# Deformable convolution and covariance attention: second normalisation, Newton ends and result split rearranged

**Trace summary.** One profiled execution on the slowest core, in us unless ns is written; L12 is line 12 of the kernel. 1 busy time (PEld: TensorE's weight loads), 2 busy tenths in 40 slices (PEclk: granted clock), 3 DMA queues, 4 the chain that ended last, 5 costly groups with the idle time before them and its releaser, 6 DMA issues.

```text
span 97.2 us, 2361 instructions
## 1 busy us (share of the span) xinstructions
PE 82.7 (85%) x873; PEld 58.1 (60%) x873; DVE 77.8 (80%) x263; ACT 64.7 (67%) x142; POOL 17.2 (18%) x41
## 2 busy tenths in 40 slices
PE   5986999999999999999980499999899999898200
PEld 4774655555555455555650299999789888776200
DVE  6659859999997999999999999999945459764410
ACT  2337289998869899878799898259122347784440
POOL 7965997000000000000000571000000000000000
PEclk9999999999999999999999957999999999999555
DMA  2584652989988586494030005000000000000066
GB/s 54 189 268 140 170 140 55 189 271 240 217 241 188 145 181 180 104 253 155 0 121 3 0 0 172 0 0 0 0 0 7 0 3 7 0 0 7 0 249 236
DMA packets 5483, 10.18 MB, mean 105 GB/s; under 512 B 1216, under 2 KB 2272, under 8 KB 5472
## 3 DMA queue, kind: packets, MB, share of 16 engines
q1 hardware_dynamic: 4784, 9.29, 34.5%
q0 software_dynamic: 528, 0.45, 1.8%
q10 hardware_dynamic: 160, 0.30, 0.9%
HBM read 1.92 MB, written 5.14 MB: 73 GB/s over the span
## 4 chain that ended last, share of the span: by engine, by line
PE 37%; DVE 37%; ACT 9%; issue 8%; DMA 3%; ACTq 1%; DVEq 0%
PE ps L708 20%; PE ps L845 5%; DVE rows_at_x L983 5%; PE ps L786 4%; ACT relu_out L615 4%; DVE rows_at_x L998 3%; DMA x_pairs<-in_x_dram 3%; PE ps L752 3%; DVE row_difference L978 3%; DVE sampled L1042 3%; DVE rows_at_x L992 3%; DVE rows_at_x L1004 2%; DVE neighbour_row L994 2%; DVE rows_at_x L1007 2%; DVE largest_abs_offset L972 2%
## 5 line engine op out<-in xcount | busy, mean ns | idle before, releaser
L708 PE MATMUL ps<-gmap,w_off_taps 128*64 128x288 f32 (+1 forms) x384 | 38.3, 414 | 0.8 <-DVE w_off_taps L952 0.8
L708 PEld LDWEIGHTS ps<-gmap,w_off_taps 128*64 128x64 f32 (+1 forms) x384 | 19.7, 133 | 18.5 <-issue 6.1
L498 ACT COPY rows_at_x<-x_differences 128x864 f32<-128x864 f32 x8 | 7.3, 916 | 2.8 <-DVE x_differences L960 2.4
L445 POOL DMA_INDIRECT slot_offset<-offset_scratch,gather_rows x1 | 2.1, 2064 | 38.1 <-DVE gather_rows L1063 38.1
L509 ACT ACTIVATE positive_offsets<-ps 128x576 f32<-128x576 f32 x8 | 5.2, 652 | 4.2 <-PE ps L708 4.2
L983 DVE COPY_PREDICATED rows_at_x<-positive_offsets,x_differences 128x864 f32<-128x864 int32 x6 | 7.1, 1180 | 0.2 <-ACT positive_offsets L509 0.2
L742 PE MATMUL ps<-ident,x_pairs 128*96 128x128 f32 x48 | 7.1, 324 | 0.0
L742 PEld LDWEIGHTS ps<-ident,x_pairs 128*96 128x96 f32 x48 | 6.9, 203 | 0.2 <-issue 0.2
L491 ACT ACTIVATE gmap<-x_pairs,gn_shift,gn_rstd 64x576 f32<-64x576 f32 x8 | 7.0, 871 | 0.1
L523 ACT ACTIVATE abs_offsets<-offsets 128x576 f32<-128x576 f32 x8 | 6.6, 823 | 0.2
L624 ACT ACTIVATE x<-ps,gn_mean_var 128x288 f32<-128x288 f32 x8 | 3.8, 501 | 3.8 <-PE ps L802 3.8
(11 more groups left out here) (211 smaller groups left out, 170.5 us busy)
## 6 DMA issues: line engine op xcount, KB each, us to landing
offset_scratch<-offsets SPq DMA_DIRECT2D x8, 288.0 KB, 3.3
hmap<-gmap SPq DMA_DIRECT2D x16, 98.0 KB, 2.7
gmap_scratch<-gmap SPq DMA_DIRECT2D x8, 196.0 KB, 3.3
gmap<-gmap SPq DMA_DIRECT2D x7, 189.0 KB, 3.3
x_pairs<-in_x_dram SPq DMA_DIRECT2D x4, 288.0 KB, 3.3
out_dram<-result SPq DMA_DIRECT2D x4, 288.0 KB, 2.6
w_off_natural<-in_L_conv_w_off_dram ACTq DMA_DIRECT2D x2, 144.0 KB, 3.7
w_natural<-in_L_conv_w_dram POOLq DMA_DIRECT2D x4, 2.0 KB, 2.4
```

Source lines behind the costliest of these rows:

```text
L498: nc.scalar.copy(rows3(hrow[:, par]), windows(dx[:, par, 0:HH, 0:W], 3, MC - 1)).then_inc(left_ok, 1)
L708: return mm(ps[out, 2 * par + chunk, 0:Q], wt[rows, slot, out], conv_window(gmap[rows, b], at, NP), start=start, stop=stop)
```

**Old kernel.**

| | us |
|---|---|
| median of 3 runs | 100.13 |
| lowest, highest | 99.56, 100.26 |
| the profiled execution, its time | 99.38 |
| the profiled execution, its span | 97.2 |
| PE busy | 82.7 (85% of the span) |
| DVE busy | 77.8 (80%) |
| ACT busy | 64.7 (67%) |
| POOL busy | 17.2 (18%) |

**Task.**

```
x = x + L0(gn(x))        # deformable 3x3 sampling, batch norm, relu, 1x1 conv
g = gn(x)                # group norm: 32 groups of 2 channels
cov  = covariance of the 64 channels of g over the 576 places, per image
Y, Z = cov / trace(cov), I
5 times:  T = 1.5 I - 0.5 Z Y;  Y = Y T;  Z = T Z
v    = column mean of  Y * sqrt(trace(cov))
a    = sigmoid(w2 relu(w1 v + b1) + b2)
out  = x + a * g
```

**Patch.** It has seven parts. (a) ScalarE makes `mom` with two instructions beside VectorE's line 1167. (b) VectorE copies groups 0, 1 and 3, ScalarE 2, 4 and 5. (c) Covariance 3 moves to bank 6, so that the diagonals of the first three pairs can be read while TensorE works on the fourth; the fourth has a fused multiply and sum; ScalarE copies the covariances to SBUF. (d) The trace has a product of its own, and the rows come in two products of 128 columns in two banks, one for each two pairs; the trace is no longer copied, and `rtr` times the reciprocal is one small instruction. (e) The eight fillers around natural(0) to natural(5) go. (f) natural(6) moves behind the first Newton round, the last vectors wait pair by pair, the third transpose of natural(7) moves behind line 871, and its copy on ScalarE comes behind the relu of the hidden layer; w2's product is made by halves so that one sigmoid over 128 x 4 does. (g) Result 3 is made half by VectorE, half by ScalarE.

```diff
@@ -175,15 +175,15 @@
         ps = ctx.enter_context(nc.psum_tensor("ps", [P, 8, BANK], f32))
         pstat = ps[:, 4, :]
-        NS_BANK = (2, 6, 7, 3)
+        NS_BANK = (2, 7, 6, 3)
         Q_DVE, Q_ACT = (0, 2), (1, 3)
         XT_BANK = (0, 1, 2, 3, 5, 6)
-        XT_ACT = (1, 3, 5)
+        XT_ACT = (2, 4, 5)
         NAT_BANK = (5, 0, 1)
         pcov = ps[:, 7, 0:T * C].rearrange("p (t c) -> p t c", c=C)
-        prow = ps[:, 3, 0:T * C].rearrange("p (t c) -> p t c", c=C)
-        ptrace = ps[:, 3, T * C:T * C + T]
+        ptrace = pstat[:, 60:60 + T]
+        ROW_BANK = (2, 3)
         places = pstat[:, 224:224 + Q]
         x_in = [sem(f"x_tile_in_{t}") for t in range(T)]
...
@@ -333,6 +339,18 @@
             return ps[:, NS_BANK[t], 0:1 + C]
+        def cov_of(t):
+
+            return pcov[:, t] if t < T - 1 else ps[:, 6, 0:C]
+
+        def row_pair(k):
+
+            return ps[:, ROW_BANK[k], 0:2 * C]
+
+        def row_of(t):
+
+            return row_pair(t // 2)[:, C * (t % 2):C * (t % 2) + C]
+
         def rows(ap):
             return ap.rearrange("p (r k) -> p r k", k=W)
@@ -391,10 +409,11 @@
             save_map(B - 1)
             for b in range(B - 2, B):
                 save_offsets(b)
-            for k in range(T // 2):
-                for engine, ts in enumerate((OUT_DVE, OUT_ACT)):
-                    sp.wait_ge(yo_ok[engine], k + 1)
-                    sp.dma_start(out_pair[:, ts[k], :], yot[:, ts[k], :]).then_inc(out_done, 16)
+            for engine, count, t in ((0, 1, 0), (1, 1, 1), (0, 2, 2), (0, 3, 3)):
+                sp.wait_ge(yo_ok[engine], count)
+                if t == T - 1:
+                    sp.wait_ge(yo_ok[1], 2)
+                sp.dma_start(out_pair[:, t, :], yot[:, t, :]).then_inc(out_done, 16)
             sp.wait_ge(gmap_saved, 16 * B)
             sp.wait_ge(off_saved, 16 * B)
             sp.wait_ge(out_done, 16 * T)
@@ -606,6 +625,10 @@
             nc.scalar.activation(stent[:], stent[:], ACT.Relu, bias=1.0, scale=-1.0).then_inc(tents_ok, 1)
             center_x(3)
             sum_of_squares(1, STATS, B)
+            act.wait_ge(sums_ok, 2)
+            for k in range(2):
+                nc.scalar.activation(mom[:, k:k + 1], sums[:, 1, k:k + 1], ACT.Identity,
+                                     bias=sums[:, 0, k:k + 1]).then_inc(mom_ok, 1)
             act.wait_ge(bn_v, 1)
             nc.scalar.activation(bnv[:, 0:1], bnv[:, 0:1], ACT.Sqrt, bias=eps[:], scale=-1.0).then_inc(bn_sd, 1)
@@ -624,14 +647,17 @@
                 nc.scalar.activation(x1[:, j], ps[:, NAT_BANK[j % 3], 0:Q], ACT.Identity,
                                      bias=mv1[:, j // 2, 0:1]).then_inc(nat_ok, 1)
-            for j in range(2):
-                copy_natural(j)
+            act.wait_ge(products_ok, 1)
+            nc.scalar.copy(covs[:, 0:T - 1], pcov[:, 0:T - 1]).then_inc(cov_ok, 1)
+            act.wait_ge(products_ok, 2)
+            nc.scalar.copy(covs[:, T - 1], cov_of(T - 1)).then_inc(cov_ok, 1)
+            copy_natural(0)
             act.wait_ge(gn2_vps, 1)
             nc.scalar.activation(sd3[:], pstat[:, 48:48 + T], ACT.Sqrt, bias=eps[:], scale=0.5).then_inc(gn2_sd, 1)
-            for j in range(2, 4):
+            for j in range(1, 4):
                 copy_natural(j)
             act.wait_ge(rtr_ok, 1)
-            nc.scalar.activation(snorm[:], tr[:], ACT.Sqrt, scale=1.0 / PIX).then_inc(sn_ok, 1)
+            nc.scalar.activation(snorm[:], ptrace, ACT.Sqrt, scale=1.0 / PIX).then_inc(sn_ok, 1)
             nc.scalar.preload_act_table(ACT.Sigmoid)
             for k in range(ITERS - 1):
                 for n, t in enumerate(Q_ACT):
@@ -645,19 +671,17 @@
                         nc.scalar.copy(S[:, t], level(t)[:, 1:1 + C]).then_inc(s_ok, 1)
                 if k in (1, 2):
                     copy_natural(3 + k)
-            for j in range(6, B):
-                copy_natural(j)
+            copy_natural(6)
             act.wait_ge(hid_ps, 1)
             nc.scalar.activation(hd[:], pstat[0:HID, 256:256 + B].rearrange("p (a n) -> p a n", a=2), ACT.Relu,
                                  bias=b1s[:]).then_inc(hid_ok, 1)
+            copy_natural(7)
             act.wait_ge(att_ps, 1)
-            for par in range(2):
-                h = slice(C * par, C * par + C)
-                last = nc.scalar.activation(att[h], pstat[h, 320 + T * par:320 + T * par + T], ACT.Sigmoid, bias=b2s[h])
-            last.then_inc(att_ok, 1)
+            nc.scalar.activation(att[:], pstat[:, 320:320 + T], ACT.Sigmoid, bias=b2s[:]).then_inc(att_ok, 1)
             act.wait_ge(out_scale_ok, 1)
-            for t in OUT_ACT:
-                nc.scalar.activation(yot[:, t], x1t[:, t], ACT.Identity, bias=c1[:, t:t + 1],
+            act.wait_ge(nat_ok, B)
+            for y, x_now, t in ((yot[:, 1], x1t[:, 1], 1), (yo[:, B - 1], x1[:, B - 1], T - 1)):
+                nc.scalar.activation(y, x_now, ACT.Identity, bias=c1[:, t:t + 1],
                                      scale=s1[:, t:t + 1]).then_inc(yo_ok[1], 1)
         @block.tensor
@@ -783,25 +807,30 @@
                     for hh in range(2):
                         for par in range(2):
                             m = xt[:, 3 * t + k, hh, C * par:C * par + C]
-                            last = mm(pcov[C * par:C * par + C, t], m, m, start=(t == 0 and k == 0 and hh == 0),
+                            last = mm(cov_of(t)[C * par:C * par + C], m, m, start=(t == 0 and k == 0 and hh == 0),
                                       stop=(t == T - 1 and k == 2 and hh == 1))
                 return last
             def remove_means(t):
                 pe.wait_ge(apart_ok, 1)
+                if t == T - 1:
+                    pe.wait_ge(xt_act, len(XT_ACT))
                 for par in range(2):
-                    mm(pcov[C * par:C * par + C, t], sapart[:, 2 * t + par], srn[:], start=False, stop=False)
-
-            def natural(j):
+                    last = mm(cov_of(t)[C * par:C * par + C], sapart[:, 2 * t + par], srn[:], start=(t == T - 1),
+                              stop=(t == T - 2))
+                return last
+
+            def natural(j, pieces=range(3)):
                 if j >= 3:
                     pe.wait_ge(nat_ok, j - 2)
                 t, hh = divmod(j, 2)
-                for k in range(3):
+                for k in pieces:
                     last = nc.tensor.transpose(ps[:, NAT_BANK[j % 3], TP * k:TP * k + TP], xt[:, 3 * t + k, hh],
                                                ident[0:TP, 0:TP])
-                last.then_inc(nat_ps, 1)
+                if k == 2:
+                    last.then_inc(nat_ps, 1)
             for g in range(3):
                 finish_group(g)
@@ -819,22 +848,25 @@
             covariance(2)
             pe.wait_ge(mc_ok, 1)
             mm(pstat[:, 56:56 + T], pairm[:], mc[:], start=True, stop=True).then_inc(gm_ps, 1)
-            for t in range(T):
-                remove_means(t)
+            for t in range(T - 1):
+                last = remove_means(t)
+            last.then_inc(first_cov_ps, 1)
+            remove_means(T - 1)
             covariance(3).then_inc(cov_ps, 1)
             natural(0)
             natural(1)
-            stay_busy(2, 2)
             pe.wait_ge(gn2_q, 1)
             mm(pstat[:, 48:48 + T], pairm[:], q3[:], start=True, stop=True).then_inc(gn2_vps, 1)
             natural(2)
             natural(3)
-            stay_busy(3, 2)
-            pe.wait_ge(rhs3_ok, 1)
-            mm(ps[:, 3, 0:T * C + T], blockones[:], rhs3[:], start=True, stop=True).then_inc(row_ps, 1)
+            pe.wait_ge(share_ok, 1)
+            mm(ptrace, blockones[:], share[:], start=True, stop=True).then_inc(trace_ps, 1)
+            for k in range(2):
+                pe.wait_ge(rhs3_ok, k + 1)
+                mm(row_pair(k), blockones[:], rhs3[:, 2 * k:2 * k + 2].rearrange("p t c -> p (t c)"), start=True,
+                   stop=True).then_inc(row_ps, 1)
             natural(4)
             natural(5)
-            stay_busy(3, 2)
             factor, square, with_u = X[:, :, 1:1 + C], X[:, :, 1:1 + C], X[:]
@@ -848,6 +880,8 @@
             for k in range(ITERS - 1):
                 for t in range(T):
                     pe.wait_ge(t_ok, T * k + t + 1)
+                    if k == 0:
+                        pe.wait_ge(first_s_ok, min(t + 2, T))
                     if k == 1:
                         pe.wait_ge(u_ok, t + 1)
                     if k:
@@ -859,20 +893,24 @@
                         products(t, level(t)[:, 1:1 + C], S, square).then_inc(s_ps, 1)
                     else:
                         products(t, level(t), S, with_u).then_inc(s_ps, 1)
-            natural(6)
-            pe.wait_ge(t_ok, T * ITERS)
+                if k == 0:
+                    natural(6)
             for t in range(T):
+                pe.wait_ge(t_ok, T * (ITERS - 1) + t + 1)
                 for par in range(2):
                     h = slice(C * par, C * par + C)
```

(59 more changed lines are left out.)

15 lines of the change are left out of this document (11 added, 4 removed).

**Effect.** The kernel now needs 2.9% less time.

The changed kernel takes 96.81 us in the median of six executions (96.56 to 98.30); the kernel before took 100.03 beside it (six, 99.44 to 101.27). The ratio is 0.9711, 95% interval 0.9671 to 0.975. The forecast was 97.8 with a range of 97.1 to 99.4: the direction is right, and the change won 2.9 us where I had put 2.31. The profiled execution took 96.70 with a span of 94.4, against 99.38 and 97.2.

The account below looks back on a forecast made before the run. The prediction took a chain of waits between engines after 60 us to bound the kernel, with no engine full. Its terms summed to 2.31 us off the median of 100.13, giving 97.8, with a range of 97.1 to 99.4.

Parts of the forecast that it names:

- (a): Batch norm moments before the relu, on ScalarE beside VectorE: VectorE gains about 0.27, of which 0.12 us was counted.
- (b): Group copies ahead of covariance(0): its wait for ScalarE's copy of group 1 goes; 0.33 us, bounds 0 and 0.5.
- (c): Diagonals behind the last covariance: three pairs done early leave 0.33 of 0.92; gain 0.59 us, root late by 0.04.
- (d): Reciprocal to first S: a separate trace makes this 1.47 instead of 1.92; gain 0.45 us.
- (e): Entry to Newton: fillers' going gains 0.10 us; natural(6) between rounds 1 and 2 costs 0.08.
- (f): The end, from the last factors: vectors 0.34, hidden layer 0.16, attention product 0.07, one sigmoid 0.27; together 0.84 us.
- (g): Output: sharing the last result gains 0 us, as SP is late, not the result; bounds 0 and 0.25.
- attention product: w2's product before the sigmoid, 0.59 at the lower clock: gain 0.07 us, bounds 0.25 lost and 0.25 won.
- The bounds: Low and high limits on the terms' gains: all low give 0.6 us, all high 3.5.
- Rival 1: Without fillers the clock falls before or in Newton for 3.41 us, losing 1.4; time 99.2 us; chance 0.22.
- Rival 2: ScalarE sets the pace: covariance copies delay the root; 0.8 of the gain goes, time 98.6 us; chance 0.13.
- Rival 3: The lower clock lasts through Newton and the end, making the kernel slower: 102.1 us; chance 0.08.

Follow-up runs that it names:

- experiment 4: Changed kernel with group copies as before (ScalarE 1, 3, 5; VectorE 0, 2, 4); ratio to the kernel before 0.9811.
- experiment 5: Changed kernel with result 3 made by ScalarE alone, as before; ratio to the kernel before 0.9759.
- experiment 12: Changed kernel with fifteen fillers in TensorE's gap ahead of the transposes and the first result in two halves with a DMA each; ratio to the kernel before 0.971.
- experiment 10: Kernel before with its eight fillers (16 records) replaced by sixteen transposes of the identity; ratio to the kernel before 1.0013.
- experiment 3: Changed kernel with w2's product in one piece and two sigmoids of 64 partitions, as before; ratio to the kernel before 0.9776.
- experiment 2: Kernel before with only its eight fillers taken out; ratio to the kernel before 1.002, median 100.51 us against 99.98.
- experiment 1: Changed kernel with its eight fillers back behind natural(1), natural(3) and natural(5); ratio to the kernel before 0.9879, median 98.19 us.

**Why the prediction was right, and where it was off.**

By start times in the two profiles, less the shift of 0.12:

| step | forecast | measured | from |
|---|---|---|---|
| (a) moments on ScalarE | 0.12 | 0.11 | relu 64.53, 64.30 |
| (b) groups | 0.33 | 0.33 | covariance(0) 68.48, 67.92; experiment 4: 0.32 |
| (c) diagonals, to line 829 | 0.59 | 0.64 | 77.60, 76.40 |
| (c) root late; its reciprocal | -0.04 | 0.07 | 78.39, 77.12 |
| (d) trace apart | 0.45 | 0.44 | first S 80.31, 78.60 |
| (e) and natural(6) in Newton | 0.02 | 0.03 | last factors 87.43, 85.69 |
| (f) vectors | 0.34 | 0.37 | pooling 88.96, 86.85 |
| (f) hidden layer | 0.16 | 0.14 | line 874 90.04, 87.79 |
| (f) attention product | 0.07 | 0.30 | sigmoid 90.67, 88.12 |
| (f) one sigmoid | 0.27 | 0.26 | 91.28, 88.47 |
| (g) last result | 0 | 0 | experiment 5 |
| sum | 2.31 | 2.69 | SP's first issue 92.37, 89.56: 2.81 |

The mechanism was the one forecast, and most terms came within 0.05. Steps (b), (e), (g) and the end have experiments of their own; (a), (c) and (d), 1.3 of the 2.69, rest on the two timelines alone.

Three terms were right in size for reasons that were not all mine. (a): VectorE gained 0.15, not 0.27, and nearly all of it reached the relu. (c): the root was not late, and VectorE took its result 0.30 behind its start instead of 0.37; why, no run shows. (e): the 0.10 and the 0.08 do not show apart. The first square comes 1.92 earlier, 0.21 more than the first S, but the second product only 1.70; behind natural(6) the next square is 1.65 earlier, and the last factors 1.74.

**The term that was mis-sized is the attention product**, 0.30 instead of 0.07. I took 0.59 "at the lower clock" from its row and asked neither what half the columns are worth there nor where the clock would fall. The profiles of experiments 12 and 10 give the two missing cases: the halves at half clock (first two lines), and the whole product of the kernel before at full clock (last two).

```profile
88.07 0.38 PE L916 MATMUL ps<-hidden,w_t 8*64 8x4 f32 x4
88.49 0.26 ACT L683 ACTIVATE attention<-ps,b_col 128x4 f32<-128x4 f32 x1
...
89.99 0.38 PE L878 MATMUL ps<-hidden,w_t 8*128 8x8 f32 x2 [0.49 <-ACT hidden L651]
90.41 0.53 ACT L656 ACTIVATE attention<-ps,b_col 64x4 f32<-64x4 f32 x2 [0.47 <-PE ps L878]
```

| product to sigmoid, us | 1.2 GHz | 2.4 GHz |
|---|---|---|
| whole, as before | 0.63 | 0.42 (experiments 3 and 10) |
| by halves | 0.42 (experiment 12) | 0.33 |

At the lower clock, for which I had priced it, the halves alone are worth 0.21, three times my 0.07; the clock then gives 0.09 more. At the higher clock the halves are worth 0.09. The clock's part is not the change's doing alone. The late fall came at 90.0 in the profile of before and at 90.1 in the changed one, but between 88.0 and 93.0 in the others: experiment 10, with the product in its old place, had it at full clock, and experiment 12, with the product 2 us early, at half. So up to 0.2 of the measured difference hangs on where the clock fell in the two profiled executions.

**The bounds.** Added up as the prediction states them they are 0.2 and 3.9, not 0.6 and 3.5. The range does not hang on them.

**Fillers.** My step (e) was read too narrowly. Alone, in the kernel before, their going gives nothing, since the clock falls (experiment 2); in the changed kernel their staying would cost 0.62 (experiment 1), of which 0.32 is the product of the moment being held: half of (c) hangs on the filler's going. In the kernel before no filler held that product: it starts 0.21 behind the moment's start, and 0.22 with the fillers out. The prediction says so in (c), but (e), where the removal is priced, does not.

**Rival 1** did not occur in the changed kernel's profile; it does in the kernel before without fillers, at less than half the price that I gave it for each us of half clock (1.2 for 6.8, not 1.4 for 3.4). I had the products' records doubled; they went from 0.23 us to between 0.31 and 0.32. The Trainium skill's rule ("TensorE: Matmul & The Clock Gate", Part 4) that I had weighed against (e) did not hold here: sixteen transposes in the place of sixteen filler records left the clock as it was (experiment 10), where their absence let it fall (experiment 2). The measurement decides, for keeping the clock; whether transposes alone bring it back, no run shows. My reading of the fall near 90, that transposes do not hold the clock, had been too quick: that stretch held one-column products as well.

**Rival 2** did not occur: the covariance copies took 0.32 and 0.21 and the root waited for neither, though with a margin of 0.02. **Rival 3** neither.

**What stays open.** By the profiled executions the change gives 2.69, by the ratio 2.9, by the medians 3.2. The interval, 2.5 to 3.3, holds the first. Where TensorE's clock comes back before the batch norm differs from execution to execution and could account for the rest; no run separates it.

**What to carry to other kernels.**

In a stage that hands work from engine to engine, sum the chain's links one by one and ask of each engine whether it is free when its turn comes. Here that gave every term but one. A filler that costs nothing starts to cost when the links around it get shorter, so it has to be weighed anew with each change of the chain. And a link that lies near a change of the clock must be priced at both clocks, since the place of that change moves from execution to execution.

**What the runs showed of the hardware.**

- The clock fell between 52.9 and 56.0 us in every profile but those with the gap filled. In six it was back 3.4 us later, in six others 6.8 us later. TensorE stands idle there, from 50.7 to 54.8 in the changed kernel's profile; the long falls began in that idle time, the short ones behind it. With the long ones the batch norm's sum of the changed kernel's variants came at 63.3 to 63.9 instead of 62.6.
- Half clock through Newton made its records of 64 columns 0.31 to 0.32 us long instead of 0.23, and Newton 0.9 us longer of 7.8: less than in proportion, as each hands over to another engine.
- ScalarE's pass from SBUF to SBUF took 0.57 for 224 columns and 0.87 for 576; VectorE's 0.46 for 352 and 0.58 for 576. Sharing small pieces buys little.
- The last instruction came 4.8 to 4.9 us behind the first issue in every kernel with four output DMAs of 288 KB, whenever the last result was ready.
